# Attention stage on TensorE: the output projection of the tile two behind placed ahead of the numerator of the tile one behind

## What was changed

In TensorE's list of a step, the six matmuls of the output projection, with their waits, move from behind the numerator and the second bucket's context to ahead of them, right behind the K and V projection. No instruction is added or taken away, and the lists of the other engines stay as they are.

```diff
--- before.py
+++ after.py
@@ -662,6 +662,19 @@
                         router_weights()
                     else:
                         project(KV[:, :], k, RW, RW + 2 * D).then_inc(s_kv, 1)
+                if live(t, 2):
+                    if isinstance(t, int) and t == 2:
+                        pe.wait_ge(s_wsp, 1)
+                        pe.wait_ge(s_rwo, 1)
+                    wait(pe, s_aTe, t - 1)
+                    wait(pe, s_res, t - 2)
+                    for m, (ap, wp) in enumerate(((0, 0), (0, 1), (1, 0))):
+                        if ap:
+                            wait(pe, s_aTl, t - 1)
+                        for g in range(KC):
+                            mm = pe.matmul(WO[:, 0:RW], attnT[ap][k % 2][:, g * P:(g + 1) * P], wout[wp][:, g, :],
+                                           start=(m == 0 and g == 0), stop=(m == 2 and g == KC - 1))
+                    mm.then_inc(s_wo, 1)
                 if live(t, 1):
                     wait(pe, s_qTe, t)
                     wait(pe, s_attn, t - 1)
@@ -675,19 +688,6 @@
                                            qT[(k - 1) % 2][:, o:o + BUCKET], mc[r][:, g, :], start=True, stop=True)
                     mm.then_inc(s_num, 1)
                     context(t - 1, (k - 1) % BT, 1)
-                if live(t, 2):
-                    if isinstance(t, int) and t == 2:
-                        pe.wait_ge(s_wsp, 1)
-                        pe.wait_ge(s_rwo, 1)
-                    wait(pe, s_aTe, t - 1)
-                    wait(pe, s_res, t - 2)
-                    for m, (ap, wp) in enumerate(((0, 0), (0, 1), (1, 0))):
-                        if ap:
-                            wait(pe, s_aTl, t - 1)
-                        for g in range(KC):
-                            mm = pe.matmul(WO[:, 0:RW], attnT[ap][k % 2][:, g * P:(g + 1) * P], wout[wp][:, g, :],
-                                           start=(m == 0 and g == 0), stop=(m == 2 and g == KC - 1))
-                    mm.then_inc(s_wo, 1)
                 if isinstance(t, int) and t == 1:
                     router_out()
```

## What the kernel has to compute

```python
q = softmax(q, axis=-1) * HEAD_DIM ** (-0.5);  k = exp(k)      # x: (4, 1024, 256), buckets of 64 tokens
b_k_cumsum = pad(cumsum(sum(b_k, axis=-2)))[:-1]               # of the buckets before
context = pad(cumsum(einsum('bhnsd,bhnse->bhnde', b_k, b_v)))[:-1]
den = einsum('bhnsd,bhnd->bhns', b_q, b_k_cumsum)
attn = einsum('bhnsd,bhnde,bhns->bhnse', b_q, context, 1 / maximum(den, 1e-6))
x = layernorm(x + attn.reshape(...) @ W_out.T)
```

## Baseline

| | before |
|---|---|
| time, median of 3 runs | 750.82 us (748.54 to 750.86) |
| the profiled execution, own time | 746.07 us |
| its span | 744.2 us |
| TensorE busy | 725.4 us, 97% |
| VectorE busy | 381.2 us, 51% |
| ScalarE busy | 455.2 us, 61% |
| GpSimd busy | 385.8 us, 52% |
| granted TensorE clock, mean | 0.999 |
| TensorE, VectorE, ScalarE busy from 100 to 140 us | 38.84, 33.19, 33.85 us of 40 |

### Its profile

How to read it: one execution, slowest core, us unless ns; L and a number is a source line. 1 busy time by engine, 2 the same in 40 slices (tenths; PEclk the granted TensorE clock), 3 DMA queues, 4 the chain that set the end, 5 groups by cost and what they waited for, 6 DMA issues and landing times.

```text
span 744.2 us, 22239 instructions
## 1 busy us (share of the span) xinstructions
PE 725.4 (97%) x6434; PEld 604.3 (81%) x6435; DVE 381.2 (51%) x1077; ACT 455.2 (61%) x1013; POOL 385.8 (52%) x429
## 2 busy tenths in 40 slices
PE   8899999998999999999999999999999999999996
PEld 6677676776888888888888888888888887788885
DVE  5788888887853333333333333333333333333566
ACT  4888888887455554555455545545554554665575
POOL 2888887885377774233343334333433333333487
PEclk9999999999999999999999999999999999999999
DMA  7788888885699994333443344334433443453754
GB/s 245 231 282 282 274 273 273 284 274 154 143 307 280 274 254 114 73 52 57 69 71 51 57 68 71 51 57 69 71 53 57 67 64 50 67 59 60 210 158 142
DMA packets 143934, 106.94 MB, mean 144 GB/s; under 512 B 79864, under 2 KB 133008, under 8 KB 143888
## 3 DMA queue, kind: packets, MB, share of 16 engines
q1 hardware_dynamic: 130592, 88.59, 44.4%
q0 software_dynamic: 13296, 17.77, 14.4%
HBM read 49.88 MB, written 42.88 MB: 125 GB/s over the span
## 4 chain that ended last, share of the span: by engine, by line
PE 82%; DMA 4%; POOL 4%; DVE 4%; issue 3%; ACT 3%; SPq 1%; DVEq 0%; POOLq 0%; ACTq 0%
PE bank L734 31%; PE bank L753 31%; PE bank L603 5%; PE bank L784 4%; PE bank L770 4%; DMA region<-in_ffn 3%; PE bank L594 3%; POOL weights L1331 2%; PE bank L674 2%; PE bank L688 2%; DVE region L1201 1%; POOL region L1419 1%; DMA region<-in_wqkvT 1%; ACT region L828 1%; PE bank L636 1%
## 5 line engine op out<-in xcount | busy, mean ns | idle before, releaser
L841 ACT ACTIVATE region<-bank,b 128x256 f32<-128x256 f32 (+1 forms) x448 | 202.8, 453 | 240.3 <-PE bank L734 188.6
L1201 DVE TENSOR_TENSOR region<-region 128x512 bf16<-128x512 f32 (+1 forms) x224 | 145.6, 650 | 224.6 <-ACT region L828 224.2
L734 PE MATMUL bank<-region,weights 128*128 128x256 bf16 x2256 | 254.6, 273 | 1.9 <-issue 0.7
L753 PE MATMUL bank<-weights,region 128*128 (+1 forms) x2208 | 250.9, 273 | 0.5
L734 PEld LDWEIGHTS bank<-region,weights 128*128 (+1 forms) x2256 | 218.2, 98 | 33.3 <-issue 6.5
L753 PEld LDWEIGHTS bank<-weights,region 128*128 128x128 bf16 x2208 | 213.7, 98 | 28.6 <-DVE region L1201 1.4
L1397 POOL DMA_INDIRECT residual_rows<-region,row_slot x71 | 114.3, 1609 | 136.9 <-DVE region L1243 119.7
L828 ACT ACTIVATE region<-region 128x512 bf16<-128x512 f32 (+1 forms) x224 | 131.7, 588 | 5.5 <-PE bank L753 3.7
L1382 POOL TENSOR_SCALAR row_slot<-mark,const 128x1 int32<-128x1 f32 x71 | 23.4, 335 | 123.7 <-DMA residual_rows<-region,row_slot 83.5
L1368 POOL DMA_INDIRECT slot_rows_split<-region,slot_i x64 | 65.6, 1025 | 28.2 <-issue 19.2
L1331 POOL TENSOR_TENSOR weights<-region,weights 128x1152 f32 (+1 forms) x32 | 76.1, 2378 | 3.1 <-ACT weights L851 3.1
(11 more groups left out here) (145 smaller groups left out, 613.0 us busy)
## 6 DMA issues: line engine op xcount, KB each, us to landing
region<-in_ffn SPq DMA_DIRECT2D x32, 576.0 KB, 4.4
slot_rows_split<-zero SPq DMA_DIRECT2D x31, 286.5 KB, 4.3
region<-token_rows_split SPq DMA_DIRECT2D x16, 512.0 KB, 5.7
region<-residual_rows SPq DMA_DIRECT2D x27, 256.0 KB, 5.8
region<-b_with_shared SPq DMA_DIRECT2D x40, 128.0 KB, 3.2
region<-in_xT SPq DMA_DIRECT2D x16, 256.0 KB, 4.5
region<-in_x SPq DMA_DIRECT2D x32, 128.0 KB, 4.2
token_rows_split<-region SPq DMA_DIRECT2D x32, 128.0 KB, 4.1
```

Of the source, the lines that this page charges most:

```text
L734: mm = pe.matmul(H[f % 4][:, 0:TILE], weights(part * ALL_W + c * FF + f * P, P), XT[p][:, xpart * KC + c, :], start=(m == 0 and c == 0), s ...
L753: mm = pe.matmul(Y[h][:, 0:D], src[:, f, h * P:(h + 1) * P], w2, start=(f == 0 and part == 0 and src is hh), stop=(f == FC - 1 and src is hl))
L841: act.activation(hf[f // 2 % 2][:, f % 2, columns(n)], H[f % 4][:, 0:width], ACT.Gelu_apprx_tanh, bias=bias).then_inc(s_g, 1)
L1201: dve.tensor_tensor(hl[:, 2 * g:2 * g + 2, columns(n)], hf[g % 2][:, :, columns(n)], hh[:, 2 * g:2 * g + 2, columns(n)], ALU.subtract).the ...
```

## On the chip

Change in run time: +3.2%.

The changed kernel takes 772.79 us (median of 4 runs, 771.82 to 776.35) against 749.75 us (748.54 to 750.86, 4 runs): a ratio of 1.0315, with a 95% interval of 1.0292 to 1.0338, or 23.0 us more. The profiled executions, with spans of 769.9 and 744.2 us, are 25.7 us apart.

What follows compares the result with a forecast made beforehand. The prediction took each step to be bound by a loop between two nearly full engines, TensorE and VectorE. A net 0.75 us a step, 31 x 0.75 = 23 us more, gave 773 us, range 761 to 784.

Steps and rivals of the forecast that it cites:

- both the wait for the low half and the projection's length count: On TensorE ahead of the numerator: the last two projection matmuls wait for L1003, or else the projection's 0.84 us is the delay.
- the denominator comes 0.84 to 1.08 us later: VectorE's L1007: starts at 130.50 instead of 129.42 in the step shown, 0.84 us later where L1003 ends with K and V.
- this delay lies on the loop: Between TensorE and VectorE: the context mask, the next context and the next projections all follow the later denominator.
- The estimate of 0.75 us net a step: Attention steps: the denominator's delay less what is given back, in 31 steps with both pieces, 23 us.
- What would be given back: The numerator's wait for ScalarE's copy, 2.8 us in all, and part of VectorE's idle time elsewhere in a step.
- TensorE idles behind the second bucket's context: On TensorE, where the projection used to be: idle time follows the second bucket's context; no size given.
- The expert stage only starts later: The stage after the attention: shifted in time only, with no added time of its own.
- its 23 us: The whole forecast increase in kernel time: 31 steps x 0.75 us.

## Review

### Why the prediction was right, and what it left out

The forecast was 773 us (761 to 784); measured were 772.8.

The main cause, as the runs show it: with the projection ahead of it, the numerator has to wait for the projection's own matmuls and for what they wait for, VectorE's low half of the transposed attention (L1003). VectorE works through its list in order and stands idle until the numerator is there, 1.16 us in each step of the changed kernel against a mean of 0.13 us before. Only then can it divide and mask the context; TensorE's next context waits for that mask, and VectorE's next low half stands behind all of it in VectorE's list. VectorE's work in a step is the same 4.3 us as before; its wait for the numerator has grown by some 1.0 us a step, and its other waits have shrunk by 0.27. The attention's step grew from 5.15 to 5.86 us; 31 steps make 22.1 of the 25.7 us between the two profiled executions.

**That both the wait for the low half and the projection's length count.** Right, and the runs show how they combine. With the wait alone added to the kernel before, everything in its old order, the kernel took 769.1 us (0.64 us more a step). With the projection's six matmuls ahead but the low half made early, so that almost nothing waited for it, it took 764.9 us (0.54 us more a step); with only the four matmuls ahead that don't need the low half, 759.7 us (0.30 us). The whole change costs 0.75 us a step and not 0.64 + 0.54, because the numerator starts behind the later of two things: the low half, or the matmuls before it. Each alone is enough for most of the loss. Inside the changed kernel both cases occur: in its fourth to sixth step the low half was in time and a step took 5.65 us, in the later ones TensorE waited for it and they took 5.78 to 6.31.

**That the denominator comes 0.84 to 1.08 us later, and that this delay lies on the loop.** Right in kind. The prediction worked with 1.00 us from the end of the low half to the denominator's start (0.28 for two matmuls, 0.72 for the numerator); it is 1.16 us: 0.05 to TensorE's next weight load, 0.34 to the numerator, 0.72 for it and 0.05 to the denominator. Of the loop it told one half, by way of the mask, the next context and the next projections on TensorE. That is the loop of the kernel with the low half early, at 5.67 us a step. In most steps of the changed kernel a second one closes later: from the mask through the rest of VectorE's own list, with one operation of GpSimd in between, to the next low half.

**The estimate of 0.75 us net a step.** It measured 0.71 over all 31 steps and 0.75 over the last 28. What would be given back was estimated and not added up; the waits bear it out: VectorE's wait for the numerator grew by some 1.0 us a step, and its other waits fell by 0.27, among them 3.7 us in 29 steps for ScalarE ahead of the low half, which is gone. The numerator's 2.8 us of waiting for ScalarE's copy are gone too.

**That TensorE idles behind the second bucket's context.** It does, 0.53 us a step, but this idle time isn't itself the loss. With two transposes (0.22 us) moved into it the kernel took 773.0 us, no less than without, since the low half was late all the same; with the low half made early as well they gave back some 5.5 us (764.9 to 759.0 us, 0.19 us a step). Only the longer of the two loops pays for an edit.

**"The expert stage only starts later": this step failed, by 1.4 us.** TensorE's granted clock fell to 0.50, its lower level of 1.2 GHz, where the attention drains, and the expert stage's first 48 matmuls took 6.83 us instead of 5.40. The prediction also had nothing for the drain, which took 2.2 us more, nor for the third step, where the projection now waits 1.93 us for GpSimd's split of the output weights, and which took 1.2 us more than before.

How near 773 came to 772.8 is luck. The prediction didn't say what its 23 us were added to: with the median on record then, 750.82 us, they give 774, and with the profiled execution's own 746.07 us, 769. The two profiled executions are 25.7 us apart and the medians 23.0, and four executions of the changed kernel range from 771.8 to 776.4 us. The terms left out and that scatter are as large as the distance between those figures.

### What to carry to other kernels

When instructions change places in an in-order list, price both what is now held behind the moved piece's waits and its busy time, and take the later of the two, not their sum: here one wait of TensorE for VectorE, with no work moved, cost 21.9 us, and the moved matmuls with almost no wait 17.7 us, where the whole change cost 23.0. Ask which result another engine waits for next, and put the piece whose result nobody needs soon behind it. To learn whether an engine's idle time is a cause or a mirror, put independent work into it: if the same time comes back as a wait further on, as 4.8 us of idle time filled came back as 5.4 us of waiting for the low half here, another loop binds, and that one has to be shortened first. The Trainium skill (Perfetto Trace Analysis, Optimization Strategy) advises finding the gaps on the engine that should be saturated and what releases them; the gap ahead of the context matmuls was released by the mask, and the runs show that the chain had to be followed one loop further back, to the low half.

### What the runs showed of the hardware

TensorE's clock fell after short stretches of waiting inside an otherwise busy kernel. With the low half made early, TensorE worked 1.42 of 3.60 us in the third step, with one wait of 2.26 us among them. The granted clock was then 0.62 in the mean of the next 3.0 us and 0.50 in the 3.3 us behind them, where four context matmuls took 1.27 us instead of 0.73. That step took 10.76 us. In the changed kernel's profile, with a wait of 1.93 us in the same place, the clock stayed at 1.00 and the step took 7.75 us: 3.0 us less for a wait 0.33 us shorter. How much of the 3.0 us is the clock's wasn't measured apart, and it isn't shown that the length of the wait decides. Where the attention drains the clock stayed at 1.00 in the kernel before, with 1.82 us of work in the last 4.00, and fell in the changed kernel, after 1.42 in 3.50. Executions of one kernel differ as well: of the four of the changed kernel the one with the lowest mean granted clock, 0.991, was the slowest, at 776.4 us.

By the Trainium skill (TensorE: Matmul & The Clock Gate, Part 1) the clock has a full and a half-rate state; the granted clock of 0.50 agrees, and the four matmuls took 1.7 times as long there.
